# A new slot order for the encoder, and first norms dealt out over the experts' units

## Chip, core and metric

The kernel runs on one core of a Trainium2 chip. The metric is the device time of one execution in microseconds, lower is better.

## What is computed

Input x is 16 batches of 256 rows of 128 numbers, normalised row by row first (no weights). Two blocks work on that same input, and their results are added to x:

```
x = L0_attn_x
xn = _layernorm(x)
x = x + _L0_attn_ref(xn, ...) + _L0_ffn_ref(xn, ...)
```

`_L0_attn_ref` is an encoder of 4 layers with 16 heads of 8 numbers, causal, with a bias that grows with the distance (ALiBi):

```
for i in range(L):
    xn = layer_norm(x, ln1_w[i], ln1_b[i])
    x = x + mha(xn, mask, in_proj_w[i], in_proj_b[i], out_proj_w[i], out_proj_b[i])
    xn = layer_norm(x, ln2_w[i], ln2_b[i])
    h = jax.nn.gelu(xn @ ffn1_w[i].T + ffn1_b[i], approximate=False)
    x = x + (h @ ffn2_w[i].T + ffn2_b[i])
return layer_norm(x, final_w, final_b)
```

`_L0_ffn_ref` is one layer of attention over 8 heads, not causal, whose projections use fewer input columns for each later quarter of the rows (the "experts").

## The kernel before

A unit is one batch in one layer: 16 units of the experts (plan F), then 64 of the encoder (plan L). Each engine has its own queue, written out in Python from one list, `slot_steps`: the list gives the steps of a slot s, each with the unit it works on, and every engine picks those that are its own. In slot s of the encoder the scores of unit s are made and exponentiated, while the maxima of unit s + 1, the projections of s + 2, the output product and the hidden layer of s - 1 and the last product of s - 2 go on. Two slots are a round. Rounds 0 and 1 and the last ones are written out; those between run in loops on the engine, where a wait compares with a register. All order within an engine comes from this list, all order between engines from semaphores.

Steps of the encoder, by engine:

- TensorE: `xt` (transposes of the normed rows, L1030), `qk` (L1059), `v` (L1069), `max` 0 to 11 (scores for the row maxima, L1084, and their mask, L1088), `negt` (transposes of the maxima), `exp` 0 to 11 (scores again, L1118), `pv` 0 to 3 (L1141), `ot`, `at`, `op` (L1159), `xt2`, `f1` (L1170), `f2` (L1182).
- ScalarE: `xt+` (an Identity with scale and bias, L960), `y` (L967), `exp` (L974, and behind it a seed, L1003: a copy of the mask into the PSUM bank of the score two numbers on, for 8 of the 12), `at+` (L985), `xt2+` (L992), `gelu` (L999).
- VectorE: `ln` (statistics), `xn`, `v+`, `max` (a reduction for each, L815), `negt+`, `pv+`, `ot+`, `op+` (sum into the state, L877, and its statistics), `xn2`, `hi`, `f2+`, `end`.
- GpSimd: `rstd`, `rstd2` (powers, L579), `lo` (the low parts, L613, and their transfers to HBM, L626), `smaxp` (a part of the stacking for the maxima, L644), `xb`, `xb2`.
- SyncE: `hi>` (transfers of the high parts), `smax>`, `stack>`, `row>` (stacking), `w:` and `w=` (start and end of a weight load).

Queries and keys go to HBM in high and low parts and come back stacked in `qst`, `blocks` (for the maxima) and `qbd`, `kst` (for the scores). `exp` has two PSUM banks in turn. `blocks` also holds the experts' queries; before the encoder may use it, GpSimd clears it (L719), behind the last unit of the experts, and SyncE writes four bias rows (L524). `qbd["L"]` is cleared by GpSimd in four parts (L700), between the rounds of the experts.

The input is loaded in quarters. VectorE makes statistics of each quarter, GpSimd the deviations (L570), and VectorE the first norm of 4 batches at a time (L749, 8 instructions). `expert_rounds` calls the functions of `between` behind the first four parts of the experts. The steps named in `EARLY` are done for the encoder's first units before the experts' last slot: for this `steps` is called for rounds -2 and -1 (first slot) with `early=True`, and later again with `early=False`.

Of the kernel before, what the change touches and what calls it, by code (L numbers as in the profile page):

```python
# [27 lines left out]
P = 128  # L28
# [23 lines left out]
class Plan:  # L52
# [21 lines left out]
    def slot_steps(self, s, last_layer):  # L74
# [9 lines left out]
        if self.causal:  # L84
            end, end_rstd, end2, end_sum, store = (
                at(k, s - 2) if last_layer else [] for k in ("end", "end_rstd", "end+", "end_sum", "store"))
            return (
                at("xb", s - 1) + at("rstd", s + 3) + part("f2", s - 2, 0) + at("ln", s + 3)
                + part("exp", s, 0) + at("v+", s + 1) + at("w:v", s + 2)
                + part("exp", s, 1) + at("ot pv+", s - 1) + at("w=qk", s + 2) + part("f2", s - 2, 1)  # L90
                + at("w:w2 at+ ot+ at", s - 1)
                + part("exp", s, 2) + at("stack>", s + 1) + at("w=v", s + 2) + at("w=w2 w=w1", s - 1) + at("w:o", s)
                + at("xt", s + 2)
                + part("exp", s, 3) + at("op", s - 1) + at("hi>", s + 2) + at("row>", s + 1) + at("w=o", s)
                + at("f2+", s - 2) + end
                + part("exp", s, 4) + at("op+ xb2", s - 1) + part("max", s + 1, 0) + at("xt+", s + 2) + part("pv", s, 0)
                + part("max", s + 1, 1, 2)
                + part("exp", s, 5) + at("xn2", s - 1)
                + part("exp", s, 6) + part("max", s + 1, 3, 4) + at("smax>", s + 2) + at("w:qk", s + 3)
                + at("qk y", s + 2)  # L100
                + part("exp", s, 7) + at("xt2", s - 1) + part("max", s + 1, 5) + at("xt2+", s - 1) + at("hi", s + 2)
                + part("exp", s, 8) + part("max", s + 1, 6) + part("pv", s, 1) + part("max", s + 1, 7)
                + part("exp", s, 9) + at("rstd2", s - 1) + end_rstd + part("max", s + 1, 8, 9, 10)
                + part("exp", s, 10) + at("lo", s + 2) + part("max", s + 1, 11)
                + part("exp", s, 11) + part("gelu", s - 1, 0, 1) + part("f1", s - 1, 0) + at("negt negt+", s + 1)
                + part("f1", s - 1, 1) + part("pv", s, 2) + at("smaxp", s + 2) + end_sum + at("xn", s + 3)
                + end2 + part("pv", s, 3) + at("w:w1", s) + at("v", s + 2) + store)
        return (
                part("pv", s - 1, 2) + at("ln", s + 2) + at("stack> v", s + 1) + part("pv", s - 1, 3)
# [12 lines left out]
    def steps(self, n, last_layer=False, slots=(0, 1), early=None):  # L122


        for step, off, *k in sum((list(self.slot_steps(s, last_layer)) for s in slots), []):
            u = 2 * n + off
            if early is not None and early != (step in EARLY or step[0] == "w"):
                continue
            if not isinstance(n, int) or 0 <= u < self.units:
# [6 lines left out]
    "xt": 1, "qk": 0, "v": 3, "at": 2, "op": 4, "xt2": 1, "negt": 2, "f2": 1, "ot": 4, "f1": (0, 1)})  # L136
# [93 lines left out]
def expert_rounds(eng, experts, encoder, join, between=(None, None, None, None)):  # L230

    for k, (n, slots) in enumerate(((-1, (0,)), (-1, (1,)), (0, (0, 1)), (1, (0, 1)))):
        experts(n, slots=slots)
        if between[k] is not None:
            between[k]()
# [6 lines left out]
    experts(EXPERT.rounds - 1, slots=(1,))  # L242
    experts(EXPERT.rounds)
# [24 lines left out]
def build(nc, x_in, wa_l, wc_l, wa_f, wc_f, fin_w, rows_q, rows_k, rows_kf, seg_in, seg_out, out):  # L268
    with ExitStack() as ctx:
# [278 lines left out]
        def _(pool):  # L548
# [752 lines left out]
```

## Time and profile before

| | |
|---|---|
| median of 3 runs | 1554.06 us (1553.75 to 1554.81) |
| profiled execution, own time | 1555.07 us |
| its span, first to last instruction | 1553.0 us |
| mean granted TensorE clock | 0.973 |
| TensorE matmul busy | 1424.0 us, 92% |
| ScalarE busy | 1232.2 us, 79% |
| VectorE busy | 1069.0 us, 69% |
| GpSimd busy | 633.2 us, 41% |

Busy time is the union of an engine's instructions; waits, branches and the issue of transfers don't count. TensorE's share is an average over a start and an experts' part in which it is often idle, and the encoder's loop, in which it nearly never is. Matmuls are pipelined, so the start of one to the start of the next tells more than the duration of one.

### The profile page before, as it was taken

To read this page: it belongs to the slowest core of one execution; us is meant where nothing else is said; L and a number is where in the kernel's file an instruction comes from. 1 tells how busy PE (TensorE), PEld (TensorE's weight loads), DVE (VectorE), ACT (ScalarE), POOL (GpSimd) and SP (SyncE) were. 2 spreads that over 40 slices of the span, in tenths; PEclk is the share of its full clock that TensorE was granted. 3 is DMA by queue.
4 is the path that set the end of the run, shared out by engine and by line. 5 is a ranking of instruction groups with operands and counts; after the bars stand their busy time and mean duration, and the time that the engine had idled before them with its cause. 6 is when DMAs were issued, how large, how long until landed. Compare 5 with 4: busy or idle time off the path is not lost.

```text
span 1553.0 us, 39617 instructions
## 1 busy us (share of the span) xinstructions
PE 1424.0 (92%) x10720; PEld 934.6 (60%) x10720; DVE 1069.0 (69%) x2802; ACT 1232.2 (79%) x2181; POOL 633.2 (41%) x1087
## 2 busy tenths in 40 slices
PE   2779997599999999999999999999999999999995
PEld 2455554256666666666666666666666666666653
DVE  5677774366777777777777767777777777777762
ACT  3334454178899999999999989999999999999884
POOL 4444444333333333333333333333333345555443
PEclk9989997689999999999999999999999999999998
DMA  6324441244444454544444445444444455444430
GB/s 181 103 83 123 122 122 62 82 122 115 128 123 128 123 127 124 143 134 128 123 122 123 129 128 136 129 128 130 122 123 131 135 142 135 133 130 129 127 93 11
DMA packets 106534, 187.78 MB, mean 121 GB/s; under 512 B 20104, under 2 KB 72456, under 8 KB 106448
## 3 DMA queue, kind: packets, MB, share of 16 engines
q1 hardware_dynamic: 91632, 150.45, 34.9%
q0 software_dynamic: 14848, 36.72, 9.0%
q8 instruction: 20, 0.33, 0.1%
q14 instruction: 34, 0.28, 0.1%
HBM read 120.87 MB, written 65.01 MB: 120 GB/s over the span
## 4 chain that ended last, share of the span: by engine, by line
PE 65%; DVE 13%; issue 9%; DMA 5%; ACT 3%; POOL 3%; SPq 1%; DVEq 0%; POOLq 0%; ACTq 0%
PE pvp L1141 13%; DVE negm L815 10%; PE mxp L1084 10%; PE exp_ps L1118 9%; PE dense L1182 6%; PE mxp L1030 6%; PE mxp L1088 6%; PE dense L1059 4%; PE dense L1170 3%; DMA blocks<-split_L 3%; PE mxp L1069 2%; PE dense L1030 2%; PE mxp L1159 2%; PE mxp L1059 1%; DMA split_F<-lo 1%
## 5 line engine op out<-in xcount | busy, mean ns | idle before, releaser
L815 DVE TENSOR_REDUCE negm<-mxp 128x2 f32<-128x512 f32 x896 | 568.1, 685 | 58.1 <-PE mxp L1088 55.1
L974 ACT ACTIVATE probs<-exp_ps 128x512 f32<-128x512 f32 x896 | 514.5, 593 | 105.9 <-PE exp_ps L1118 99.0
L1118 PE MATMUL exp_ps<-qbd_l,kst_l 128*128 128x512 f32 x768 | 346.6, 479 | 14.1 <-ACT exp_ps L1003 10.5
L1084 PE MATMUL mxp<-blocks,qst 104*128 104x512 f32 x768 | 333.6, 466 | 6.1 <-DMA blocks<-split_L 5.5
L1003 ACT ACTIVATE exp_ps<-masktf 128x512 f32<-128x512 f32 x513 | 308.7, 602 | 22.1 <-POOL rest L671 5.8
L1088 PE MATMUL mxp<-maskb,identb 128*128 128x256 bf16 (+1 forms) x768 | 247.6, 322 | 0.0
L613 POOL TENSOR_TENSOR lo<-y,hi 128x512 fp32r<-128x512 f32 x80 | 102.6, 1282 | 268.2 <-DVE hi L790 268.2
L1141 PE MATMUL pvp<-probs,vst_l 128*32 128x256 f32 (+1 forms) x4096 | 207.3, 332 | 0.0
L1084 PEld LDWEIGHTS mxp<-blocks,qst 104*128 104x128 f32 x768 | 148.2, 193 | 48.2 <-issue 31.0
L1141 PEld LDWEIGHTS pvp<-probs,vst_l 128*32 128x32 f32 x4096 | 111.0, 109 | 95.1 <-issue 36.6
L1088 PEld LDWEIGHTS mxp<-maskb,identb 128*128 128x128 bf16 x768 | 75.1, 98 | 148.9 <-issue 133.3
L679 POOL TENSOR_TENSOR xb<-state,wc_l 128x128 f32<-128x128 f32 x128 | 55.8, 457 | 264.3 <-DVE state L877 264.3
L1118 PEld LDWEIGHTS exp_ps<-qbd_l,kst_l 128*128 128x128 f32 x768 | 140.3, 196 | 22.6 <-ACT probs L974 12.1
L1182 PE MATMUL dense<-wc_l,hid 128*128 128x128 f32 x1024 | 140.4, 279 | 1.7 <-ACT hid L999 1.6
L644 POOL DMA_DIRECT2D blocks<-split_L x128 | 68.5, 542 | 174.0 <-DVE negt L854 146.3
L1170 PE MATMUL dense<-xnt,wc_l 128*128 128x256 f32 x512 | 134.4, 387 | 0.7 <-ACT xnt L992 0.7
L1182 PEld LDWEIGHTS dense<-wc_l,hid 128*128 128x128 f32 x1024 | 124.1, 191 | 5.6 <-ACT hid L999 2.7
L783 DVE TENSOR_SCALAR xn<-state,mv,rstd 128x128 f32 (+1 forms) x288 | 92.3, 360 | 33.2 <-POOL rstd L579 33.2
L579 POOL TENSOR_TENSOR rstd<-veps,half 128x2 f32<-128x2 f32 x144 | 102.7, 713 | 12.0
L999 ACT ACTIVATE hid<-dense,wc_l 128x256 f32<-128x256 f32 x256 | 100.6, 475 | 3.6 <-PE dense L1170 2.8
L1170 PEld LDWEIGHTS dense<-xnt,wc_l 128*128 128x128 f32 x512 | 94.6, 195 | 12.3 <-ACT xnt L992 0.9
L626 POOL DMA_DIRECT2D split_L<-lo x128 | 78.5, 613 | 43.0 <-POOL lo L613 37.6
(99 smaller groups left out, 1922.6 us busy)
## 6 DMA issues: line engine op xcount, KB each, us to landing
split_L<-hi SPq DMA_DIRECT2D x256, 128.0 KB, 2.1
qst<-split_L SPq DMA_DIRECT2D x64, 384.0 KB
kst_l<-split_L SPq DMA_DIRECT2D x64, 384.0 KB
qbd_l<-split_L SPq DMA_DIRECT2D x256, 96.0 KB
split_L<-lo POOLq DMA_DIRECT2D x128, 128.0 KB, 2.3
blocks<-split_L POOLq DMA_DIRECT2D x128, 96.0 KB, 4.2
blocks<-split_L SPq DMA_DIRECT2D x128, 96.0 KB
split_F<-hi SPq DMA_DIRECT2D x64, 128.0 KB, 2.1
```

What stands on the lines that cost most here:

```text
L579: pool.tensor_tensor(rstd[:, k, s, :], veps[:, k, s, :], half[:, 0:NT], ALU.pow).then_inc(done, 1)
L613: pool.tensor_tensor(lo[:, s, :], y[:, s, :], hi[:, s, :].bitcast(F32), ALU.subtract)\
L815: dve.tensor_reduce(heads[:, g, first:first + count], bank[MAX_BANK + k % 3].rearrange("p (h t) -> p h t", h=count), AX.X, ALU.max, negate ...
L974: act.activation(probs[:, g, ch, :], exp_ps[:, k % 2, :], ACT.Exp, scale=plan.scale).then_inc(q.b_exp, 1)
L1003: act.activation(exp_ps[:, bank, :], masktf.rearrange("p h t -> p (h t)"), ACT.Copy)\
L1030: last = pe.transpose(out_bank[0:src.shape[1], k * width:(k + 1) * width], src, ident[:, :])
L1084: pe.matmul(o, qst[0:BIAS_END, g, qt * P:(qt + 1) * P], kbd[0:BIAS_END, first:first + count, g, 0:keys], start=True, stop=True, skip_group ...
L1088: last = pe.matmul(diagonal, identb[:, :], maskb[:, 0:count, :], start=False, stop=True, skip_group_check=True)
L1118: last = pe.matmul(o, kst[plan.name][:, s, g, kt * P:(kt + 1) * P], rhs, start=seeder not in ("ACT", "DVE"), stop=True, skip_group_check=True)
L1141: last = pe.matmul(pvp[32 * col:32 * col + 32, region * T + q0:(region + 1) * T], v, src, start=lead, stop=fin_, skip_group_check=True, ti ...
L1170: last = pe.matmul(o[:, (f % 2) * T:(f % 2 + 1) * T], wc["L"][:, C_W1 + f * P:C_W1 + (f + 1) * P], xnt[:, 1, s, :], start=True, stop=True)
L1182: last = pe.matmul(o[:, k * D:(k + 1) * D], hid[:, s, f, k * P:(k + 1) * P], wc["L"][:, C_W2 + f * D:C_W2 + (f + 1) * D], start=(f == 0), ...
```

## The change

It has four parts.

1. The list of the encoder's slot is written anew, with other PSUM banks for some steps. For ScalarE the order of a slot was exp 0, exp 1, at+, exp 2 to 4, xt+, exp 5, 6, y, exp 7, xt2+, exp 8 to 11, gelu; now it is xt+, exp 0, exp 1, at+, exp 2 to 5, y, exp 6, 7, xt2+, exp 8 to 11, gelu. For TensorE pv 3, v and xt open the slot, f2 0 stands behind exp 1, and pv 1 and 2 close the slot. For VectorE max 0 stands before op+, max 1 to 3 before hi and xn2. `lo` and `smaxp` are listed for unit s + 1 instead of s + 2.
2. The first norms of batches 4 to 15 become a step `first` of the experts' slot, in front of `ln`. The second half of the statistics moves behind the first slot, the second half of the deviations behind the early steps of the second.
3. `qbd["L"]` is cleared by ScalarE, in four copies with scale 0, before its first other work.
4. `blocks` is cleared as soon as the experts' last scores are made; VectorE no longer waits there for all experts' results, ScalarE waits for their last pv instead.

```diff
-                at("xb", s - 1) + at("rstd", s + 3) + part("f2", s - 2, 0) + at("ln", s + 3)
-                + part("exp", s, 0) + at("v+", s + 1) + at("w:v", s + 2)
-                + part("exp", s, 1) + at("ot pv+", s - 1) + at("w=qk", s + 2) + part("f2", s - 2, 1)
-                + at("w:w2 at+ ot+ at", s - 1)
-                + part("exp", s, 2) + at("stack>", s + 1) + at("w=v", s + 2) + at("w=w2 w=w1", s - 1) + at("w:o", s)
-                + at("xt", s + 2)
-                + part("exp", s, 3) + at("op", s - 1) + at("hi>", s + 2) + at("row>", s + 1) + at("w=o", s)
...
-                + part("exp", s, 10) + at("lo", s + 2) + part("max", s + 1, 11)
-                + part("exp", s, 11) + part("gelu", s - 1, 0, 1) + part("f1", s - 1, 0) + at("negt negt+", s + 1)
-                + part("f1", s - 1, 1) + part("pv", s, 2) + at("smaxp", s + 2) + end_sum + at("xn", s + 3)
-                + end2 + part("pv", s, 3) + at("w:w1", s) + at("v", s + 2) + store)
+                at("w:v", s + 2) + at("w:w1", s - 1) + at("v+", s + 1) + part("pv", s - 1, 3) + at("pv+", s - 1)
+                + at("v", s + 1) + at("xt+ xt", s + 2)
+                + part("exp", s, 0) + at("ln", s + 3) + at("ot+", s - 1)
+                + part("exp", s, 1) + part("f2", s - 2, 0) + at("stack>", s + 1) + at("w:w2 w=w1 xb ot", s - 1)
+                + part("f2", s - 2, 1) + at("at+", s - 1) + at("f2+", s - 2) + end + at("hi> w=v", s + 2)
+                + at("w=w2", s - 1) + at("w:qk", s + 3) + at("w:o", s)
+                + part("exp", s, 2) + at("at", s - 1)
+                + part("exp", s, 3) + part("max", s + 1, 0) + at("op+", s - 1) + at("lo", s + 1) + at("op", s - 1)
+                + part("exp", s, 4) + at("qk", s + 2) + part("max", s + 1, 1)
+                + part("exp", s, 5) + at("y", s + 2) + part("max", s + 1, 2, 3) + at("hi", s + 2)
+                + part("exp", s, 6) + at("xn2", s - 1) + part("max", s + 1, 4)
+                + part("exp", s, 7) + at("xt2+", s - 1) + part("max", s + 1, 5, 6) + part("pv", s, 0) + at("xt2", s - 1)
+                + part("exp", s, 8) + part("max", s + 1, 7)
+                + part("exp", s, 9) + part("max", s + 1, 8, 9, 10) + at("smaxp", s + 1)
+                + part("exp", s, 10) + part("max", s + 1, 11)
+                + part("exp", s, 11) + part("f1", s - 1, 0) + at("row>", s + 1) + at("w=qk", s + 3) + at("w=o", s)
+                + at("negt negt+", s + 1) + at("xb2", s - 1) + part("gelu", s - 1, 0) + part("f1", s - 1, 1)
+                + part("gelu", s - 1, 1) + part("pv", s, 1) + at("xn", s + 3) + end2 + part("pv", s, 2)
+                + at("rstd2", s - 1) + at("rstd", s + 3) + end_rstd + end_sum + at("smax>", s + 2) + store)
...
-    "xt": 1, "qk": 0, "v": 3, "at": 2, "op": 4, "xt2": 1, "negt": 2, "f2": 1, "ot": 4, "f1": (0, 1)})
+    "xt": 0, "qk": 1, "v": 3, "at": 0, "op": 4, "xt2": 1, "negt": 4, "f2": 3, "ot": 2, "f1": (0, 1)})
...
+    experts(-1, slots=(0,))
+    if first_done is not None:
+        first_done()
+    experts(-1, slots=(1,), early=True)
+    if projected is not None:
+        projected()
+    experts(-1, slots=(1,), early=False)
+    experts(0)
+    experts(1)
...
     experts(EXPERT.rounds - 1, slots=(1,))
+    if scored is not None:
+        scored()
     experts(EXPERT.rounds)
...
+            def clear_blocks():
+                pool.wait_ge(S["F"].b_s, EXPERT.exp_chunks * GROUPS * EXPERT.units)
+                pool.memset(blocks[0:ALIBI_ROW].bitcast(F32), 0.0).then_inc(s_cleared, 1)
...
+            def first_norm(b, quarter):
+
+                dve.wait_ge(s_rstd, quarter + 1)
+                for t in range(NT):
+                    r = b * NT + t
+                    last = dve.tensor_scalar(state[:, b, t, :], rest[:, b, t, :], mv_all[:, r, 0:1],
+                                             rstd_each[:, r, :], ALU.subtract, ALU.mult)
+                last.then_inc(s_norm, 1)
...
-            expert_rounds(dve, experts, encoder, join,
-                          (lambda: first_norm(1), lambda: dve.wait_ge(s_w, 16 * 3), second_half_of_statistics, second_half_of_norms))
-            dve.wait_ge(S["F"].c_done, BATCH)
+                dve.wait_ge(s_w, 16 * 3)
+
+            expert_rounds(dve, experts, encoder, join, first_done=second_half_of_statistics)
...
+            act.wait_ge(s_init, 5)
+            for k in range(4):
+                nothing = ident[0:ALIBI_ROW, :].unsqueeze(1).to_broadcast([ALIBI_ROW, ENCODER.heads, P])
+                part = qbd["L"][0:ALIBI_ROW, k // 2, 8 * (k % 2):8 * (k % 2) + 8, :].rearrange("p h (a t) -> p (h a) t", t=P)
+                act.activation(part, nothing, ACT.Copy, scale=0.0).then_inc(s_initv, 1)
...
-            act.wait_ge(S["F"].c_done, BATCH)
+            act.wait_ge(S["F"].b_pv, GROUPS * EXPERT.units)
```

## Rows read from the trace of the kernel before

**Rows 1.** Busy time by stretch, in the encoder's loop; columns as the second line says.

```profile
core 0: us, PE busy (x) PEld busy (x) DVE busy (x) ACT busy (x) POOL busy (x), PEclk, DMA share, GB/s
...
1000.00:1040.00 40.00, 39.56 (x321) 26.32 (x320) 28.29 (x76) 37.19 (x67) 15.16 (x28) 1.00 0.45 125
```

**Rows 2.** In order of time, VectorE: start us, us, engine, line, names [idle before].

```profile
411.20 0.42 DVE L877 TENSOR_TENSOR state<-mxp,xb 128x256 f32 x1 [1.49 <-PE mxp L1159]
...
1476.68 0.42 DVE L877 TENSOR_TENSOR state<-mxp,xb 128x256 f32<-128x256 f32 x1 [1.80 <-PE mxp L1159]
...
1496.75 0.42 DVE L877 TENSOR_TENSOR state<-mxp,xb 128x256 f32<-128x256 f32 x1 [1.78 <-PE mxp L1159]
```

**Rows 3.** In order of time, TensorE, end of one loop slot and start of the next.

```profile
1011.33 0.38 PE L1030 MATMUL mxp<-ident,negm 128*16 128x128 f32 x2 [0.15 <-DVE negm L815]
...
1012.50 1.24 PEld L1141 LDWEIGHTS pvp<-probs,vst_l 128*32 128x32 f32 x32 [0.33 <-issue]
...
1014.53 1.13 PE L1182 MATMUL dense<-wc_l,hid 128*128 128x128 f32 x8
...
1015.41 0.71 PE L1118 MATMUL exp_ps<-qbd_l,kst_l 128*128 128x512 f32 x2
```

**Rows 4.** In order of time, ScalarE, the same place.

```profile
1014.40 1.28 ACT L974 ACT_TABLE_LOAD   x1
...
1015.93 0.60 ACT L974 ACTIVATE probs<-exp_ps 128x512 f32<-128x512 f32 x1 [0.24 <-PE exp_ps L1118]
```

**Rows 5.** In order of time, TensorE and ScalarE, a slot written out behind the loop.

```profile
1471.33 0.72 PE L1118 MATMUL exp_ps<-qbd_l,kst_l 128*128 128x512 f32 x2
...
1471.89 1.28 ACT L974 ACT_TABLE_LOAD   x1 [1.59 <-PE exp_ps L1118]
...
1475.70 0.47 PE L1118 MATMUL exp_ps<-qbd_l,kst_l 128*128 128x512 f32 x1 [0.46 <-ACT exp_ps L1003]
```

**Rows 6.** In order of time, ScalarE alone, the last unit.

```profile
1537.73 0.56 ACT L992 ACTIVATE xnt<-dense,wc_l 128x256 f32<-128x256 f32 x1 [4.64 <-PE dense L1030]
1540.52 0.84 ACT L999 ACTIVATE hid<-dense,wc_l 128x256 f32<-128x256 f32 x2 [2.23 <-PE dense L1170]
```

**Rows 7.** In order of time, VectorE, the state's sum of the slot of rows 3.

```profile
1000.79 0.42 DVE L877 TENSOR_TENSOR state<-mxp,xb 128x256 f32 x1 [1.38 <-PE mxp L1159]
```

**Rows 8.** In order of time, VectorE, experts' units 3 and 6.

```profile
57.27 0.43 DVE L844 TENSOR_TENSOR xnt<-xnt,seg_rows 128x256 f32<-128x256 f32 x1 [0.21 <-ACT xnt L960]
...
112.17 0.42 DVE L844 TENSOR_TENSOR xnt<-xnt,seg_rows 128x256 f32<-128x256 f32 x1 [0.86 <-ACT xnt L960]
```

**Rows 9.** In order of time, norms between the rounds, and two ordinary slots.

```profile
99.82 7.71 DVE L749 TENSOR_SCALAR state<-rest,mv_all,rstd_all 128x128 f32<-128x128 f32 x16
...
188.13 0.25 DVE L774 BATCH_NORM_AGGREGATE mv<-stats 128x2 f32<-128x6 f32 x2
...
201.55 0.25 DVE L774 BATCH_NORM_AGGREGATE mv<-stats 128x2 f32<-128x6 f32 x2
...
202.15 0.23 POOL L577 TENSOR_SCALAR veps<-mv 128x2 f32<-128x2 f32 x1
```

**Rows 10.** In order of time, GpSimd, a quarter's deviations.

```profile
70.41 1.67 POOL L570 TENSOR_TENSOR rstd_all<-veps_all,half 128x8 f32<-128x8 f32 x1
```

**Rows 11.** Transfers by issuing line: times, KB each, median us to landing.

```profile
split_L<-lo POOLq DMA_DIRECT2D x128, 128.0 KB, 2.3
```

**Rows 12.** In order of time, ScalarE, its first step of the experts.

```profile
16.67 0.56 ACT L960 ACTIVATE xnt<-mxp,wa_f 128x256 f32<-128x256 f32 x1 [8.25 <-PE mxp L1030]
```

**Rows 13.** In order of time, from the experts to the encoder's first maximum.

```profile
260.22 1.30 POOL L613 TENSOR_TENSOR lo<-y,hi 128x512 fp32r<-128x512 f32 x1 [3.22 <-DVE hi L790]
...
262.11 1.21 POOL L626 DMA_DIRECT2D split_L<-lo  x2 [0.59 <-POOL lo L613]
...
281.65 3.51 POOL L719 MEMSET blocks<- 96x4096 f32 x1
...
285.18 2.49 SPq L524 DMA_DIRECT2D blocks<-kst_l  x4
...
292.94 0.80 PE L1084 MATMUL mxp<-blocks,qst 104*128 104x512 f32 x1 [1.62 <-DMA blocks<-split_L]
```

More of the change, by code:

```diff
@@ L95, in slot_steps @@
[L95 to L101, printed above, removed]
@@ L128, in steps @@
                 continue
+            if step == "first" and isinstance(n, int) and u < QUARTER:
+                continue
             if not isinstance(n, int) or 0 <= u < self.units:
@@ L227, in wait_for_projections, with expert_rounds @@
         eng.wait_ge(q.lo_parts[s], 16 * 2 * EXPERT.rounds)
[L230 to L235, printed above, removed]
+def expert_rounds(eng, experts, encoder, join, first_done=None, projected=None, scored=None):
+    experts(-1, slots=(0,))
[7 more added lines that the diff above has]
+    experts(1)
     with eng.Fori(2, EXPERT.rounds - 1) as n:
@@ L741, in statistics_of_quarter @@
                 last.then_inc(s_mv, 1)
-            def first_norm(k):
-                dve.wait_ge(s_rstd, k + 1)
-                for b in range(k * QUARTER, (k + 1) * QUARTER):
-                    for t in range(NT):
-                        r = b * NT + t
-                        last = dve.tensor_scalar(state[:, b, t, :], rest[:, b, t, :], mv_all[:, r, 0:1],
-                                                 rstd_all[:, r:r + 1], ALU.subtract, ALU.mult)
-                    last.then_inc(s_norm, 1)
+            rstd_each = rstd_all.rearrange("p (r k) -> p r k", k=1)
+            def first_norm(b, quarter):
[5 more added lines that the diff above has]
+                last.then_inc(s_norm, 1)
             def quarter_statistics(k):
@@ L759, in _ @@
             quarter_statistics(1)
-            first_norm(0)
+            for b in range(QUARTER):
+                first_norm(b, 0)
             dve.wait_ge(s_w_first, 16 * 2)
@@ L833, in steps @@
                     bt = u % BATCH if plan.causal else u
-                    if step == "ln":
+                    if step == "first":
+                        first_norm(u, 3 if not isinstance(u, int) or u >= 2 * QUARTER else u // QUARTER)
+                    elif step == "ln":
                         if plan.causal:
@@ L1214, in _ @@
             expert_rounds(pe, experts, encoder, lambda: wait_for_projections(pe, S["F"]),
-                          (None, others_loaded, None, None))
+                          projected=others_loaded)
             pe.wait_ge(s_ones, 1)
```

21 lines of the change are left out of this document (3 added, 18 removed).

## The prediction

> **What bounds the kernel now.** I read the busy time by stretch first, then one slot of the encoder's loop in order of time on each engine, then the waits, then the chain of waits at the places where it leaves TensorE. In the loop TensorE is busy 39.56 of 40 us at a granted clock of 1.00, and ScalarE 37.19 [rows 1]. So a slot is as long as TensorE's own list, and ScalarE is the one engine with almost nothing to spare.
>
> The sum of state that follows the attention comes once a slot on VectorE. From its fifth to its sixty-first occurrence, 56 slots, 1065.48 us pass: 19.03 us a slot. The next one, in the rounds written out after the loop, takes 20.07 [rows 2].
>
> That difference of 1.0 us explains what the change will do. In the loop ScalarE ends the gelu, loads the table for exp at 1014.40, in time in which it has nothing to do, and starts exp 0 at 1015.93, 0.52 us after TensorE began its product [rows 3, 4]. In the written-out rounds the load comes behind the wait for that product: product at 1471.33, load from 1471.89 to 1473.17. TensorE then has to wait for ScalarE's seeds before exp 3, for 0.46 us, which begins at 1475.70, 4.37 us after exp 0 [rows 5]. The reader is to see one thing: a table load that lies behind a wait is paid by TensorE, because exp 2 and exp 3 need the seeds that ScalarE writes after exp 0 and exp 1.
>
> **The change, part by part.**
>
> *ScalarE in the encoder's slot.* The new order puts xt+ (an Identity) between the gelu and exp 0. It waits for the transposes xt, which TensorE now does as the last thing before exp 0. An Identity after a gelu loads no table: the last unit's xnt at 1537.73 and its gelu at 1540.52 have no load between them [rows 6]. So nothing asks for exp's table until exp 0, and the load comes behind xt+. From the start of xt on TensorE: 0.5 until ScalarE can start (0.52 and 0.56 for the exps [rows 3 to 5]), 0.56 for xt+ [rows 6], 1.28 for the load [rows 4], so exp 0 starts 2.34 later. From exp 0 on ScalarE to exp 3 on TensorE it is 1475.70 - 1473.17 = 2.53 [rows 5]. Sum: 4.87 us from xt to exp 3.
>
> The page "ScalarE: Activation LUTs" of the Trainium skill (Table sets: the hidden batching unit) says that copy and identity are in every set, and the trace agrees with the missing load at 1540.52. Its section What ACT_TABLE_LOAD costs gives 2.66 us for a switch, drain included; here exp follows the load at once, so the sum takes 1.28, and by the page's figure a slot would be 1.4 us longer still.
>
> *TensorE's order.* What is left after exp 3 is read from the written-out slot: 20.07 - 4.37 = 15.70 us from exp 3 to the next exp 0. Off it goes the quarter f2 0, which moves between exp 1 and exp 2 and so covers part of the wait: 1015.41 - 1014.53 = 0.88 [rows 3]. The three groups of pv become two, since pv 1, 2 and 3 now stand together; a group's first weight load is preceded by 0.33 us of idle [rows 3], so between 0 and 0.33 goes off, and I take 0.3 because the new list has no other gap there. 15.70 - 0.88 - 0.30 = 14.52, and the new slot is 4.87 + 14.52 = 19.4 us.
>
> *VectorE's order.* Between the state's sum (op+) and the transposes of the maxima (negt) VectorE has 10.54 us in the old slot, 1000.79 to 1011.33, and negt still waits 0.15 for it [rows 3, 7]. Now max 0 comes before the sum and all other work stays behind it, in a slot in which the sum comes late, since it hangs on exp 3. Lower bound: nothing, TensorE's list is longer. Upper bound: VectorE is dense for the whole 10.54. Then exp 3 plus about 0.7 to the product, about 0.9 to the sum (both my estimates from one max and one product on a slot's list), 10.5 to negt, and from negt to the next xt 1.2 to the pv groups and 2.9 for three of them and v, estimated from the 1.17 and 2.03 us of rows 3 with half as much pv added: 4.87 + 16.2 = 21.1, which can't be quite so, as the 10.54 contains waiting. I take 0.1 for it, near the lower end: 19.5 us a slot.
>
> Against 19.03: 0.47 x 56 = +26.3 us. What was lost in single slots to late transfers (part of the 19.03) is hidden by the longer slot; that is in the comparison already. In about six written-out slots the load is late before and after: 6 x (19.5 - 20.1) = -3.6 us.
>
> *The first norms.* Over three slots the experts' units need 54.90 us (57.27 to 112.17) [rows 8], where an undisturbed slot has 13.42 (188.13 to 201.55) [rows 9]: 54.90 - 40.26 = 14.6 us, which come from two statistics, sixteen norms in 7.71 us and memsets of POOL that stand in front of everything. They go. The statistics move behind the first slot, where VectorE would wait for the second unit's deviation anyway. What comes instead: in twelve slots two norms before ln. Each costs 7.71 / 16 = 0.48 beside a busy POOL, so at most 0.96 a slot. POOL starts on the deviation at 202.15, VectorE's part is ready at 201.80 [rows 9]: 0.35 of it is covered. At most 0.6, at least nothing; POOL is only issuing then, so I take 0.3: +3.6 us. The two deviations of quarters, 1.67 us each and some 2.0 with their sum [rows 10], now stand between POOL's low parts and its stacking of unit 1: 4.0, of which the landing of those parts hides 2.3 [rows 11]: +1.7, bounds 0 and 4. Sum -14.6 + 3.6 + 1.7 = -9.3 us.
>
> *Clearing of the queries.* ScalarE does it in four copies before its first xt+, where it is idle for 8.25 us [rows 12]. Four times 2048 columns at 0.60 for 512 [rows 4] are 9.6 at most, which would be 1.4 late; nothing is the other end, and I take nothing, as a long copy has its fixed part once. Off POOL it frees time beside other waits.
>
> *Clearing of the blocks.* It goes from 281.65 to the end of the scores, in an idle POOL, and all behind it could begin 3.51 us earlier: SP's bias rows at 285.18, the stacking, the first maximum at 292.94 [rows 13]. But the step lo is now listed one slot later. For unit 0 it then falls outside the steps done ahead of the join (it ran at 260.22) and comes when POOL is free at 281.65: 1.30 for lo, its transfers issued by 3.10 after its start, and landed 2.3 later [rows 11, 13]. That is 287.05. Both queues' stacking waits for that, SP's too. Before, SP was through with the bias rows at 287.67 and the maximum came 5.27 later; now 287.05 + 5.27 = 292.3: -0.6 us, bounds -5 and +1.
>
> Sum: +26.3 - 3.6 - 9.3 - 0.6 = +12.8 us on the profiled execution's 1555.07 (span 1553.0 and 2.1 around it), which is 1.0 above the median of 1554.06. On the median: **1567 us**.
>
> **The rivals.**
>
> *The slot gets shorter.* If exp 0 can start within about 0.9 us of its product, exp 2 waits for nothing, and TensorE's list decides: 19.03 less 0.3 for pv, 0.15 for negt and some 0.1 for late transfers gives 18.5, 56 x -0.53 = -30, less 13.5: about 1511 us. This decides if the load comes before xt+ and before its wait. For it: in the loop the load at 1014.40 does stand ahead of a wait [rows 4]. Against it: that wait is for exp alone, and an Identity needs no load. Chance 0.1.
>
> *The load is early in every second slot.* A loop's body has two slots; if the load were put at the first activation of a body, even slots would hide it: mean (19.5 + 18.5) / 2 = 19.0, -1.7 - 13.5: about 1539 us. Against it: in the rows the load stands at the exp that needs it. Chance 0.07. The page "ScalarE activation tables: per-element evaluation and per-set limits" of the Trainium skill (Table sets in the compiler and the runtime) says that loads are placed per block, by the longest run, which is this case.
>
> *The late load is there but f2 covers it.* The slot is 18.95 to 19.25: then -4 to +12 and -13.5, 1537 to 1553 us. Chance 0.15. For it: 4.87 holds estimates of 0.1 to 0.2.
>
> *VectorE's chain decides.* 19.9 to 20.4 a slot, +49 to +77 less 13: 1590 to 1618 us. For it: negt waits for VectorE already. Chance 0.1.
>
> *My forecast*, a slot of 19.3 to 19.75: 1556 to 1581 us. Chance 0.58.
>
> **How the numbers follow.** The likeliest case gives 1567. Left out of the range are the shorter slot, the upper rival and the edge of the third: 1538 to 1583 holds about 0.8. A measurement here tells 0.2%, 3 us, from no change. Faster: 0.1 + 0.07 and most of the third, 0.27 in all; within 0.2%: 0.06; slower: 0.67.
>
> **What would show it.** ScalarE's queue in a loop slot: gelu, a wait of over 1 us, xnt, load, exp 0 more than 2 us after its product. Idle of TensorE before exp 2 and exp 3, ended by ScalarE's seeds. A slot of 19.5 by the state's sum. In the experts' part three slots of 13.5 where 18.3 stood. lo of the encoder's first unit after 281 less some 9. I am wrong if the load stands ahead of xnt, or if negt's wait grows past 0.5 us.

## The result and the profile after

The changed kernel takes **1705.4 us** (median of 4 runs, 1703.76 to 1705.68) where the kernel before takes 1553.9 (4 runs beside it, 1552.52 to 1554.81): a ratio of 1.097, 95% interval 1.096 to 1.099. The profiled execution has a span of 1701.8 us against 1553.0. The forecast was 1567, with a range of 1538 to 1583: the direction was right and the size was not. Between the two profiled spans 148.8 us were added where 12.8 were expected.

To find the place, I take the same windows of 40 us as in [rows 1], now of the changed kernel. One is in the middle of a layer, one at a layer's boundary, one in the last layer.

```profile
core 0: us, PE busy (x) PEld busy (x) DVE busy (x) ACT busy (x) POOL busy (x), PEclk, DMA share, GB/s
...
640.00:680.00 40.00, 33.06 (x252) 22.50 (x251) 20.63 (x58) 28.16 (x50) 12.44 (x23) 0.91 0.42 115
...
1000.00:1040.00 40.00, 37.95 (x314) 25.29 (x313) 27.62 (x73) 35.80 (x65) 15.29 (x30) 1.00 0.41 119
...
1360.00:1400.00 40.00, 26.27 (x173) 18.05 (x172) 18.26 (x53) 22.78 (x42) 13.23 (x24) 0.83 0.38 106
```

In the middle of a layer TensorE is busy 37.95 of 40 us, a little less than before. In the last layer it is 26.27. The granted clock is 0.91 and 0.83 in the two windows with less work, which is looked at below. The loss has places. The state's sum on VectorE, which is L881 now, dates them as in [rows 2]:

```profile
337.25 0.42 DVE L881 TENSOR_TENSOR state<-mxp,xb 128x256 f32<-128x256 f32 x1 [0.16 <-PE mxp L1163]
...
416.80 0.42 DVE L881 TENSOR_TENSOR state<-mxp,xb 128x256 f32 x1
...
1316.51 0.42 DVE L881 TENSOR_TENSOR state<-mxp,xb 128x256 f32 x1
...
1621.13 0.42 DVE L881 TENSOR_TENSOR state<-mxp,xb 128x256 f32<-128x256 f32 x1 [0.16 <-PE mxp L1163]
```

These are the 1st, 5th, 50th and 61st sums. Before, the 1st stood at 332.13, the 5th at 411.20, the 61st at 1476.68. The experts' 16th xt+ stands at 232.00 (231.83 before). So, in us:

| stretch | before | after | difference | forecast |
|---|---|---|---|---|
| start to the experts' 16th xt+ | 231.8 | 232.0 | +0.2 | -9.3 |
| from there to the first sum | 100.3 | 105.2 | +4.9 | -0.6 |
| 1st to 5th sum | 79.1 | 79.6 | +0.5 | in the last row |
| 5th to 61st sum, 56 slots | 1065.5 | 1204.3 | +138.8 | +26.3 |
| 61st sum to the end | 76.3 | 80.7 | +4.4 | -3.6 |

Within the 56 slots there are three kinds. Thirty-nine take 19.50 us on average (19.45 to 19.69). Six, two at each of three layer boundaries, take 25.0, 22.0, 24.8, 20.1, 25.2 and 22.1. The eleven of the last layer take 26.6 to 28.6, 304.6 us in all (1316.51 to 1621.13). Over all of them, against 19.03 a slot, that is +18 us for the ordinary ones, +25 for the six and +95 for the eleven. The forecast knew only the first kind.

**The ordinary slot is what was forecast.** TensorE and ScalarE in order of time, in the loop of the changed kernel:

```profile
1028.77 0.38 PE L1034 MATMUL dense<-ident,xn 128*128 128x128 f32 x2
1028.90 0.71 PE L1122 MATMUL exp_ps<-qbd_l,kst_l 128*128 128x512 f32 x2
...
1029.39 0.56 ACT L964 ACTIVATE xnt<-dense,wa_l 128x256 f32<-128x256 f32 x1 [1.39 <-PE dense L1034]
...
1029.97 1.28 ACT L978 ACT_TABLE_LOAD   x1
...
1031.27 0.60 ACT L978 ACTIVATE probs<-exp_ps 128x512 f32<-128x512 f32 x1
...
1032.55 0.50 PE L1122 MATMUL exp_ps<-qbd_l,kst_l 128*128 128x512 f32 x1 [0.27 <-ACT exp_ps L1007]
...
1033.70 0.50 PE L1122 MATMUL exp_ps<-qbd_l,kst_l 128*128 128x512 f32 x1 [0.43 <-ACT exp_ps L1007]
```

The load stands behind xt+ (the xnt at 1029.39), exp 0 on ScalarE starts 2.37 us after its product, and from xt to exp 3 it is 4.93 us (forecast 4.87). TensorE stands before exp 2 and exp 3 for ScalarE's seeds.

**In the last layer something else ends the slot.** VectorE, GpSimd, SyncE and TensorE in one slot of it, in order of time:

```profile
1355.19 0.58 DVE L905 TENSOR_SCALAR tmp<-state,mv,rstd 128x128 f32 x2
...
1355.95 0.74 POOL L612 TENSOR_TENSOR tmp<-tmp,fin 128x256 f32<-128x256 f32 x1 [7.39 <-DVE tmp L905]
1357.01 0.73 POOL L617 TENSOR_TENSOR fo<-tmp,rest 128x256 f32<-128x256 f32 x1 [0.31 <-POOL tmp L612]
...
1357.81 0.88 POOL L664 TENSOR_TENSOR xb<-state,wc_l 128x128 f32<-128x128 f32 x2
...
1358.64 1.28 POOL L621 TENSOR_TENSOR lo<-y,hi 128x512 fp32r<-128x512 f32 x1
...
1360.53 1.25 POOL L634 DMA_DIRECT2D split_L<-lo  x2 [0.60 <-POOL lo L621]
...
1363.38 0.33 SPq L426 DMA_DIRECT2D qst<-split_L  x1
...
1364.13 1.07 POOL L652 DMA_DIRECT2D blocks<-split_L  x2 [2.36 <-DMA split_L<-lo]
...
1369.17 0.79 PE L1088 MATMUL mxp<-blocks,qst 104*128 104x512 f32 x1 [6.10 <-DMA blocks<-split_L]
```

The reader is to see one queue. GpSimd stands 7.39 us at the final norm's weighting (L612, `end_sum`), which waits for VectorE's norm (L905), and VectorE gives that only behind the last maxima. `xb` and `lo` are queued behind it. `lo` starts at 1358.64, its parts land, both queues stack them, and the first maximum can start at 1369.17, with TensorE idle for 6.10. The maxima come behind that, the norm behind the maxima, and the circle is closed at 27 us. The medians of ten such circles are 12.2 us from the first maximum to negt, 2.1 to L612, 2.6 to `lo` and 10.4 to the next first maximum.

The lower clock is part of this loss and not its cause. While TensorE idles before the first maximum, the granted clock falls to the lower of its two levels (1.2 GHz): from 1366 to 1373 it is 0.51, from 1373 to 1393 it is 1.00. In the middle of a layer, with the clock at 1.00, the first maximum is 10.45 us ahead of negt, so the clock makes up to 1.8 of the 8 us that such a slot is longer. In experiment 2 below, where the idle time is gone, it is 1.00 from 1360 to 1400.

Before, `lo` ran ahead of the wait. GpSimd in the last layer of the kernel before:

```profile
1411.75 0.73 POOL L604 TENSOR_TENSOR tmp<-tmp,fin 128x256 f32<-128x256 f32 x1
...
1413.55 0.87 POOL L656 TENSOR_TENSOR xb<-state,wc_l 128x128 f32<-128x128 f32 x2
...
1423.79 1.28 POOL L613 TENSOR_TENSOR lo<-y,hi 128x512 fp32r<-128x512 f32 x1 [1.97 <-DVE hi L790]
```

This `lo` belongs to the unit after next and waits only for its own cast; the first maximum of its unit comes some 12.4 us behind it (median).

At a layer's boundary the place in GpSimd's queue is the same and the wait another:

```profile
641.41 0.57 SPq L454 DMA_DIRECT2D qbd_l<-negt  x1
642.47 0.87 POOL L664 TENSOR_TENSOR xb<-state,wc_l 128x128 f32<-128x128 f32 x2 [7.49 <-SPq L518]
643.30 1.27 POOL L621 TENSOR_TENSOR lo<-y,hi 128x512 fp32r<-128x512 f32 x1
...
653.99 0.80 PE L1088 MATMUL mxp<-blocks,qst 104*128 104x512 f32 x1 [4.50 <-DMA blocks<-split_L]
```

`xb` needs SyncE's word that the new output weights are there (`w=o`, L518), and SyncE gives it behind `row>` (L454), which waits for negt at the slot's end. `lo` stands behind `xb`.

### The profile page after: what moved, and what is told of

It reads as the page before. It is cut to its first block, busy times and chain, and to the rows that moved or that the text cites. A ratio compares the mean times of both kernels' runs of the same rounds, so it can differ in the third digit from the quotient of the medians.

```text
span 1701.8 us, 39755 instructions
## 1 busy us (share of the span) xinstructions
PE 1435.4 (84%) x10720; PEld 948.1 (56%) x10720; DVE 1055.5 (62%) x2802; ACT 1236.6 (73%) x2185; POOL 626.5 (37%) x1083
## 4 chain that ended last, share of the span: by engine, by line
DVE 28%; PE 26%; issue 19%; ACT 10%; DMA 8%; POOL 5%; DVEq 1%; SPq 1%; POOLq 1%; ACTq 0%
DVE negm L817 20%; PE pvp L1145 6%; DMA blocks<-split_L 4%; ACT probs L978 4%; ACT L978 4%; PE dense L1174 3%; PE exp_ps L1122 3%; PE mxp L1088 3%; DVE xn L785 2%; DMA split_L<-lo 2%; ACT exp_ps L1007 2%; PE mxp L1163 2%; PE mxp L1034 2%; PE mxp L1073 2%; PE mxp L1092 2%
## 5 line engine op out<-in xcount | busy, mean ns | idle before, releaser
L817 DVE TENSOR_REDUCE negm<-mxp 128x2 f32<-128x512 f32 x896 | 554.2, 680 | 251.0 <-PE mxp L1092 241.7
L1122 PE MATMUL exp_ps<-qbd_l,kst_l 128*128 128x512 f32 x768 | 368.4, 493 | 47.8 <-ACT exp_ps L1007 45.0
L1092 PE MATMUL mxp<-maskb,identb 128*128 128x256 bf16 (+1 forms) x768 | 251.8, 328 | 0.0
L1145 PE MATMUL pvp<-probs,vst_l 128*32 128x256 f32 (+1 forms) x4096 | 193.0, 329 | 0.0
L1122 PEld LDWEIGHTS exp_ps<-qbd_l,kst_l 128*128 128x128 f32 x768 | 148.8, 200 | 78.0 <-ACT exp_ps L1007 60.6
L1186 PE MATMUL mxp<-wc_l,hid 128*128 128x128 f32 x1024 | 139.6, 279 | 13.1 <-DVE vst_l L806 11.7
L1186 PEld LDWEIGHTS mxp<-wc_l,hid 128*128 128x128 f32 x1024 | 124.2, 191 | 38.3 <-issue 36.7
L806 DVE TENSOR_TENSOR vst_l<-mxp,wa_l 128x64 f32<-128x64 f32 x256 | 39.6, 217 | 159.6 <-PE mxp L1073 159.6
L785 DVE TENSOR_SCALAR xn<-state,mv,rstd 128x128 f32 (+1 forms) x288 | 100.7, 389 | 26.1 <-POOL rstd L587 26.1
L964 ACT ACTIVATE xnt<-dense,wa_l 128x256 f32<-128x256 f32 x64 | 36.1, 565 | 99.8 <-PE dense L1034 99.8
L587 POOL TENSOR_TENSOR rstd<-veps,half 128x2 f32<-128x2 f32 x144 | 102.9, 715 | 12.0
```

The source lines that it names most:

```text
L587: pool.tensor_tensor(rstd[:, k, s, :], veps[:, k, s, :], half[:, 0:NT], ALU.pow).then_inc(done, 1)
L785: last = dve.tensor_scalar(xn[:, k, s, t, :], source[:, t, :], mv[:, k, s, t, 0:1], rstd[:, k, s, t:t + 1], ALU.subtract, ALU.mult)
L817: dve.tensor_reduce(heads[:, g, first:first + count], bank[MAX_BANK + k % 3].rearrange("p (h t) -> p h t", h=count), AX.X, ALU.max, negate ...
L1092: last = pe.matmul(diagonal, identb[:, :], maskb[:, 0:count, :], start=False, stop=True, skip_group_check=True)
L1122: last = pe.matmul(o, kst[plan.name][:, s, g, kt * P:(kt + 1) * P], rhs, start=seeder not in ("ACT", "DVE"), stop=True, skip_group_check=True)
L1145: last = pe.matmul(pvp[32 * col:32 * col + 32, region * T + q0:(region + 1) * T], v, src, start=lead, stop=fin_, skip_group_check=True, ti ...
```

## The experiments

Ten kernels ran. Each is compared with the kernel before on its own chip; the medians of before were 1552.5 to 1554.9.

**1. The low parts back in their slot.** Alone the place of `lo` in the list:

```diff
-    ... + at("op+", s - 1) + at("lo", s + 1) + at("op", s - 1)
+    ... + at("op+", s - 1) + at("op", s - 1)
...
-    + at("rstd2", s - 1) + at("rstd", s + 3) + end_rstd + end_sum ...
+    + at("rstd2", s - 1) + at("rstd", s + 3) + at("lo", s + 2) + end_rstd + end_sum ...
```

> The changed kernel with one step of GpSimd's list moved: the low parts of a unit are made one slot earlier, right behind the deviations and ahead of the final norm's steps and of xb. Theory (the low parts' place in GpSimd's queue is the cause of nearly all of the loss): the last layer's slots fall from 27.6 to about 19.5 us (-100), the slow pairs at the layer boundaries from 25.0 and 22.0 to 19.5 (-22), the third slot behind the join -5, and the first maximum comes some 7 us earlier, as the first unit's low parts are again made ahead of the join: about 1570 us in all. Rival (SyncE's queue, with the row of maxima and the weight waits ahead of the stacking, sets the slow slots): they stay, 1695 to 1705 us.

Measured: 1619.3 us (1.041, 1.039 to 1.043). Every long slot is gone: boundaries and last layer take 20.3 us like all others, and the first maximum comes at 285.50 (291.13 in the changed kernel, 292.94 before). Only one written-out slot, the 60th, is still 22.0. So the place of `lo` makes the long slots. But the ordinary slot went from 19.50 to 20.3 (20.35 on the mean of the 56), which the expectation didn't have: 56 x 0.85 = 48 us, nearly all of the miss. VectorE in one slot of this run:

```profile
1015.60 0.42 DVE L881 TENSOR_TENSOR state<-mxp,xb 128x256 f32 x1
...
1018.75 0.42 DVE L792 CAST hi<-y 128x512 fp32r<-128x512 f32 x1
1019.08 1.56 DVE L785 TENSOR_SCALAR xn<-state,mv,rstd 128x128 f32 x2
1020.56 4.87 DVE L817 TENSOR_REDUCE negm<-mxp 128x2 f32<-128x512 f32 x8
...
1035.95 0.42 DVE L881 TENSOR_TENSOR state<-mxp,xb 128x256 f32 x1
```

**2. The final norm sooner.** `lo` stays where the change has it; the waits ahead of it go, in the last layer alone:

```diff
-    ... + at("smaxp", s + 1)
+    ... + at("smaxp", s + 1) + end_rstd
...
-    ... + part("max", s + 1, 2, 3) + at("hi", s + 2)
+    ... + part("max", s + 1, 2, 3) + at("hi", s + 2) + end2
...
-    ... + at("xn", s + 3) + end2 + part("pv", s, 2) + at("rstd2", s - 1) + at("rstd", s + 3) + end_rstd + end_sum ...
+    ... + at("xn", s + 3) + part("pv", s, 2) + at("rstd2", s - 1) + at("rstd", s + 3) + end_sum ...
```

> The changed kernel with only the last layer's final norm listed sooner: GpSimd's deviation behind its part of the stacking, VectorE's norm behind the cast hi and not behind the last maxima. Theory (in the last layer GpSimd stands at the weighting of the final norm until VectorE has finished the maxima, and xb and the low parts behind it come late): the last layer's slots go from 27.6 to 19.5-20.5 us, 1705 - 90 to 100 = 1605 to 1615 us; the layer boundaries keep their 25 us slots. Rival (SyncE's store or stacking order holds the last layer): no change, 1700 to 1705 us.

Measured: 1614.2 us (1.038, 1.036 to 1.040), 91 us below the changed kernel. The last layer's slots are 20.3, the boundaries keep theirs (24.8 and 22.1 at the first). SyncE's order was not touched, so it isn't what holds the last layer. A slot takes 20.3 there and 19.5 elsewhere, since the norm L905 now lies between the sum and negt:

```profile
1459.40 0.60 DVE L905 TENSOR_SCALAR tmp<-state,mv,rstd 128x128 f32 x2
1459.91 1.07 DVE L785 TENSOR_SCALAR xn<-state,mv,rstd 128x128 f32 x2
```

It adds 0.51 us ahead of xn2, and xn2 takes 1.07 where it has 0.73 in an ordinary slot of this run, with GpSimd's L612 beside it: together the 0.85.

**3. xb behind the low parts.**

```diff
-    + at("w:w2 w=w1 xb ot", s - 1) ... + at("lo", s + 1) + at("op", s - 1)
+    + at("w:w2 w=w1 ot", s - 1) ... + at("lo", s + 1) + at("xb", s - 1) + at("op", s - 1)
```

> The changed kernel with only GpSimd's bias addition xb moved behind the low parts. Theory (at a layer boundary xb waits 7.5 us for SyncE's word that the output weights are there, which SyncE gives only behind the row of maxima, and the low parts queue behind it): the slots of 25 and 22 us become 19.5, -22 us over three boundaries and -3 to -6 at the third slot, and in the last layer the low parts start 0.9 us sooner, -11 us: 1665 to 1675 us. Rival (the boundary slots are held by SyncE's own queue): only the -11 us of the last layer, 1695 us.

Measured: 1707.6 us (1.098, 1.096 to 1.100), no gain at all. In the total both the theory and the rival missed. The slots tell them apart: the boundary slots are 20.3 and 20.4 where 25.0 and 22.0 stood, so `xb`'s wait is their cause, and the last layer keeps 26.0 to 28.3. What ate the gain is again the ordinary slot, 20.34. VectorE and GpSimd in this run:

```profile
1042.97 0.42 DVE L792 CAST hi<-y 128x512 fp32r<-128x512 f32 x1
...
1043.31 1.56 DVE L785 TENSOR_SCALAR xn<-state,mv,rstd 128x128 f32 x2
...
1043.47 1.31 POOL L621 TENSOR_TENSOR lo<-y,hi 128x512 fp32r<-128x512 f32 x1
...
1044.79 4.87 DVE L817 TENSOR_REDUCE negm<-mxp 128x2 f32<-128x512 f32 x8
```

In the changed kernel xn2 takes 0.73 there (1038.83), since `xb` runs beside it and `lo` only from 1039.86 on, beside the maxima, which are not held up. Here the second instruction of xn2 ends with `lo`. A single one lasts up to 1.35 us in this run, against a median of 0.33. So `xb` ahead of `lo` does two things: it costs the boundaries, and it keeps `lo` off xn2.

**4. The experts' second slot in one piece.**

```diff
-    experts(-1, slots=(1,), early=True)
+    experts(-1, slots=(1,))
     if projected is not None:
         projected()
-    experts(-1, slots=(1,), early=False)
```

> The changed kernel with the experts' second slot given out in one piece again, the second half of the deviations behind it. Theory (given out in two pieces, SyncE's queue has the high parts of the second unit ahead of the stacking of the first, so the first maxima come at 45 us and not at 32): the slot of 21.7 us becomes 13.5, 1705 - 8 = 1697 us. Rival (the deviations on GpSimd make that slot long): it stays, or shows up one slot later, 1703 to 1706 us.

Measured: 1702.7 us (1.096, 1.093 to 1.098; 1699.9 to 1705.7), too near to tell by the time. By the trace the third slot went from 21.7 to 17.1 us, half of what the theory gave. The stacking of the first unit and its first maxima, in the changed kernel:

```profile
23.80 15.71 SPq L413 DMA_DIRECT2D split_F<-hi  x8
...
39.76 0.38 SPq L442 DMA_DIRECT2D kst_f<-split_F  x1
...
45.09 4.77 PE L1096 MATMUL mxp<-kst_f,blocks 127*128 127x256 f32 x16 [8.55 <-DMA blocks<-split_F]
```

SyncE issues the high parts of both units as one group of eight, because `hi>` is one of the early steps and `stack>` is not: the first unit's stacking waits for the second unit's projections. In one piece the stacking comes at 27.70 and the maxima start at 33.84. What is left of the long slot is the two deviations of quarters on GpSimd, 41.92 to 45.92, ahead of the third unit's own.

**5. xn2 before the cast.** Experiment 1, and VectorE's xn2 ahead of hi, so that GpSimd can't have `lo` beside it:

```diff
-    ... + at("hi", s + 2) + part("exp", s, 6) + at("xn2", s - 1) + part("max", s + 1, 4)
+    ... + at("xn2", s - 1) + at("hi", s + 2) + part("exp", s, 6) + part("max", s + 1, 4)
```

> The run with the low parts one slot earlier (1619 us), and on top VectorE's second norm xn2 listed before the cast hi instead of behind it. In that run every slot took 20.34 us where the changed kernel has 19.49, and xn2 took 1.56 us beside GpSimd's low parts where it takes 0.73 otherwise. Theory (the two hold each other up at SBUF, and VectorE's list from the state's sum to negt sets the slot): xn2 takes 0.6 again, the maxima follow at once, a slot is 19.5 us: 1619 - 57 x 0.86 = 1570 us. Rival (the slot is longer because xb now comes late, or because of GpSimd's transfers): slots stay at 20.3, 1615 to 1620 us.

Measured: 1560.4 us (1.0045, 1.003 to 1.006). xn2 takes 0.59, an ordinary slot 19.4 (19.33 and 19.41 in turn), and in the last layer too:

```profile
1022.50 0.59 DVE L785 TENSOR_SCALAR xn<-state,mv,rstd 128x128 f32 x2
```

The theory holds. The time is 10 us below the expectation, of which the slots give 5 (19.40 on the mean where 19.5 was expected); the rest I leave open. With `lo` back and xn2 undisturbed, the change is worth +0.45% and not +9.7%. xn2 took 0.73, 1.56 and 0.59 us: in the changed kernel, with `lo` beside it, and now. The page "SBUF — State Buffer" of the Trainium skill (Who interferes with whom) says that VectorE and GpSimd share one pair of ports as an exclusive lock, which a `tensor_scalar` such as this norm can take, and that the later one is blocked for the whole of the other's instruction. The traces agree, with up to 1.35 us for one norm of 0.33 beside a `lo` of 1.31.

**6. xt+ later.** Experiment 5, and ScalarE's xt+ behind exp 1:

```diff
-    + at("v", s + 1) + at("xt+ xt", s + 2) + part("exp", s, 0) ... + part("exp", s, 1) + part("f2", s - 2, 0)
+    + at("v", s + 1) + at("xt", s + 2) + part("exp", s, 0) ... + part("exp", s, 1) + at("xt+", s + 2) + part("f2", s - 2, 0)
```

> The same as the run with xn2 first, and on top ScalarE's xt+ listed behind exp 1 instead of ahead of exp 0. Theory (the table load stands behind xt+ and its wait, and costs the slot the time until exp 3): the load goes back between the gelu and exp 0's wait, exp 0 starts 0.5 us after its product, exp 2 and exp 3 wait for no seed, and a slot takes 18.4 to 18.9 us: 57 x 0.85 = 48 us below the run with xn2 first, about 1522 us. Rival (the load stays behind exp 0's wait, as in the slots written out behind the loop before): exp 3 gains only the 0.56 of xt+ and its wait, 19.0 us a slot, about 1543 us. Second rival (VectorE's list sets the slot): no change.

Measured: 1519.8 us (0.979, 0.977 to 0.981). An undisturbed slot takes 18.44, the mean of the 56 is 18.68. ScalarE and TensorE:

```profile
1003.93 1.28 ACT L978 ACT_TABLE_LOAD   x1
...
1004.80 0.71 PE L1122 MATMUL exp_ps<-qbd_l,kst_l 128*128 128x512 f32 x2
...
1005.31 0.60 ACT L978 ACTIVATE probs<-exp_ps 128x512 f32<-128x512 f32 x1
...
1007.94 0.48 PE L1122 MATMUL exp_ps<-qbd_l,kst_l 128*128 128x512 f32 x1
...
1019.28 0.10 PEld L1034 LDWEIGHTS mxp<-ident,negm 128*16 128x16 f32 x2 [0.53 <-DVE negm L817]
```

The load starts 0.87 us before the product, exp 0 follows 0.51 behind it, and exp 2 has no wait. Taking xt+, and with it the load, out of the way is worth 0.95 us in an undisturbed slot (19.39 to 18.44) and 0.72 on the mean of the 56, in part since some slots now wait for `blocks` to land (14 times between 400 and 1300, 5.7 us in all). The weight load ahead of negt waits about 0.5 us for VectorE, as it does in the kernel before (0.55).

**7. The old list, all else new.** The encoder's list and banks as before, the experts' part and the clearings as changed.

> The changed kernel with the encoder's slot list and banks of the kernel before; so only the experts' part, the clearing of the queries and of the blocks are new. Theory (the new list is all of the encoder's loss, and the low parts one slot later hold back the join): encoder slots as before, 18.9 us; the experts' part ends where it did (the slot of 21.7 us and 0.4 us a slot eat what the three short slots save), and the first maximum comes 7 to 9 us sooner, as the first unit's low parts are made ahead of it: 1554 - 8 = 1546 us, 1541 to 1551. Rival (the join or the experts' part is slower of itself): 1553 to 1560 us.

Measured: 1544.7 us (0.993, 0.991 to 0.996; 1539.7 to 1549.0). Slots as before (18.8, mean 19.05), and the first maximum at 282.71, 10.2 us sooner than before (2.2 of it because the experts' part ended sooner). So the clearing of the blocks is worth far more than 0.6 us when the low parts don't hold it back, and all of the encoder's loss is in the list.

**8. The deviations in two gaps.** The slots of experiment 4 in one piece for all engines but GpSimd, which makes one quarter's deviations in each of two slots, while its low parts land:

```diff
+    for n, slot in ((-1, 1), (0, 0)):
+        if projected is None:
+            experts(n, slots=(slot,))
...
+        else:
+            experts(n, slots=(slot,), early=True)
+            projected(slot)
+            experts(n, slots=(slot,), early=False)
+    experts(0, slots=(1,))
```

> The changed kernel with the experts' slots in one piece on all engines but GpSimd, and one quarter's deviations in each of two slots, put where GpSimd waits for its low parts to land. In the run in one piece the third slot was still 17.1 us, with both quarters' deviations (4.0 us) ahead of the third unit's deviation. Theory: the third slot takes 13.5 us, 3.6 less than in the run in one piece: 1699 us. Rival (the third slot is long for another reason, as the statistics): 17.1 stays, 1702 us.

Measured: 1690.1 us (1.087, 1.084 to 1.090). The third slot is 13.2 us, and the 16th unit's xt+ comes at 221.0 where it stood at 232.0; counted from the first xt+, 203.8 us for 212.1. The third slot is as expected. The time is 9 us below the expectation, of which the traces give 1.3 to the input's earlier landing (below); the rest I leave open.

**9. All mended.** Experiments 6 and 8 together.

> The run with xt+ later (1520 us), and on top the experts' slots in one piece with GpSimd's deviations in two gaps, which took the end of the experts' part from 232.0 to 221.0 us in its own run. Theory: the two don't touch: 1520 - 8 to 11 = 1510 us, 1506 to 1514. Rival (what is saved in the experts' part is lost again at the join): 1517 to 1521 us.

Measured: **1509.6 us** (0.971, 0.969 to 0.973). The two add up.

**10. The low parts late in the kernel before.** The counter-test: the old kernel with this part of the change alone, `lo` and the `smaxp` that stacks what `lo` sends.

```diff
-    at("xb", s - 1) + at("rstd", s + 3) ...
+    at("xb", s - 1) + at("lo smaxp", s + 1) + at("rstd", s + 3) ...
...
-    + part("exp", s, 10) + at("lo", s + 2) + part("max", s + 1, 11)
+    + part("exp", s, 10) + part("max", s + 1, 11)
...
-    ... + part("pv", s, 2) + at("smaxp", s + 2) + end_sum ...
+    ... + part("pv", s, 2) + end_sum ...
```

> The kernel before with one part of the change: the low parts and GpSimd's part of the stacking listed for unit s + 1, behind xb, instead of for s + 2 behind the cast. Theory (what stands ahead of the low parts in GpSimd's queue, the final norm in the last layer and xb's wait for the weights at the boundaries, becomes the slot's): the ordinary slots stay at 18.9, the twelve slots of the last layer become 25 to 27.5 us (+75 to +100) and two slots at each of three boundaries 3 to 6 us longer (+20): 1645 to 1680 us. Rival (the low parts late are harmless in the old order, as the first maximum comes behind the state's sum there): 1550 to 1565 us.

Measured: 1693.6 us (1.089, 1.086 to 1.091), 14 above the upper end of what was expected. The ordinary slots stay as before (median 18.9), one slot at each boundary takes 26.5 to 28.1, and those of the last layer 26.9 to 29.5. GpSimd and TensorE there:

```profile
1427.72 0.72 POOL L609 TENSOR_TENSOR fo<-tmp,rest 128x256 f32<-128x256 f32 x1 [0.32 <-POOL tmp L604]
1428.41 0.87 POOL L656 TENSOR_TENSOR xb<-state,wc_l 128x128 f32<-128x128 f32 x2
1429.24 1.27 POOL L613 TENSOR_TENSOR lo<-y,hi 128x512 fp32r<-128x512 f32 x1
...
1439.55 0.80 PE L1084 MATMUL mxp<-blocks,qst 104*128 104x512 f32 x1 [6.68 <-DMA blocks<-split_L]
```

It is the picture of the changed kernel's last layer, in the old order. Moving `lo` and `smaxp` is enough to make the long slots, and experiment 1 shows that moving `lo` back is enough to remove them. It isn't enough to remove the loss: that takes experiment 5, with xn2 out of `lo`'s way.

## Why the prediction was wrong

**The step that failed is "Clearing of the blocks".** It says "But the step lo is now listed one slot later" and follows that for unit 0 at the join alone. The same sentence holds for all 64 units. In each of them `lo` now stands behind end_rstd, end_sum and xb in GpSimd's queue instead of ahead of them, and each of these waits for something that comes at a slot's end. Nothing was priced for it: the sum has no term for GpSimd's queue in the encoder, and late transfers were put at nothing, as "hidden by the longer slot". TensorE's idle time before the maxima shows how far off that was, the kernel before first:

```profile
L1084 PE MATMUL mxp<-blocks,qst 104*128 104x512 f32 x768 | 333.6, 466 | 6.1 <-DMA blocks<-split_L 5.5 <-DVE negm L815 0.3
...
L1088 PE MATMUL mxp<-blocks,qst 104*128 104x512 f32 x768 | 333.6, 461 | 105.6 <-DMA blocks<-split_L 105.4
```

The late `lo` cost 22 us in the six boundary slots (139.3 - 6 x 19.50) and 90 us in the eleven (304.6 - 11 x 19.50), which is 112 of the 136 us that the forecast missed. There is more of the kind before the first sum and between the 61st and the 62nd (26.7 for 20.1). The rows of before would have shown that `lo` is issued well ahead of the first maximum there, and the list shows what is put in front of it; I read the list for ScalarE, TensorE and VectorE, and not for GpSimd.

**The slot on ScalarE and TensorE: right in size, in one link by luck.** Forecast 19.5, measured 19.50; load behind xt+, 4.93 us from xt to exp 3 for 4.87; waits before exp 2 and 3 as said. The changed kernel also shows the case itself that the prediction read off the last unit: the Identity at 1029.39 follows a gelu with no load between them, and the load took 1.28 us and not the larger price that the prediction mentions.

From exp 3 to the next xt the prediction took TensorE's own list (14.52 us) and gave VectorE 0.1. The traces show VectorE there. In ordinary slots (medians) the state's sum comes 1.64 us behind exp 3, negt 9.14 behind the sum, with VectorE busy for 8.70 of it, exp 0 is 3.95 behind negt, and exp 3 4.73 behind exp 0. In experiment 1 the 9.14 becomes 9.97 and in experiment 5 9.02, the other three stay the same within 0.01, and the slot follows, 20.3 and 19.4. So the slot goes by the path that the prediction gave as its upper bound, with its 1.6 to the sum, but 9.14 where it had 10.5. That TensorE's list came to the same length is luck.

Experiment 6 shows what the late load was worth, 0.95 us in an undisturbed slot. The first rival's condition, a load ahead of the wait, didn't hold in the change; where experiment 6 makes it hold, its slot comes out nearly as said, 18.44 undisturbed and 18.68 on the mean for 18.5. The rival with an early load in every second slot is refuted: the slots are all 19.45 to 19.69. So is the rival in which f2 covers the load (18.95 to 19.25).

**VectorE's order: the sign for it was a poor one.** negt waits 0.15 to 0.16, as before, and in experiments 1 and 3 as well, though there the slots of the rival "VectorE's chain decides" (19.9 to 20.4) came true, at 20.3, by 0.83 us more in one instruction group. A wait of over 0.5 us at negt, the sign that the prediction named, never showed.

**The first norms: forecast -9.3, measured -2.4** (from the first to the 16th xt+, 214.57 to 212.12). The three long slots did go: their 54.9 us became 40.3. The term for the norms: the nine slots from the 7th xt+ on took 0.41 us more each (13.71 for 13.30) where I had 0.3. But the split into early and late steps was priced as "+1.7" for GpSimd's deviations, and SyncE's queue was left out, where `stack>` got behind the next unit's `hi>`: the third slot took 21.7 where 13.1 stood, +8.6. Experiments 4 and 8 show 4.6 us of it for SyncE's order and 3.9 for the deviations.

**Clearing of the queries on ScalarE: nothing, as forecast.** The four copies took 7.3 us in all, where 9.6 was the upper end. The first product of TensorE starts at 15.91 before and at 15.91 again in experiments 5 and 6, which have the four copies. In the profiled execution after it starts at 18.52, as the input's second quarter landed later (VectorE's statistics at 11.26 for 8.69). In the profiled executions of the ten kernels that have the four copies this lies between 8.69 and 12.13, and in experiment 10, which doesn't have them, it is 9.19, so it is the loads and not the change.

**The join: first maximum forecast at 292.3, measured 291.13**, counted from an experts' part that ended at the same time. `lo` came at 280.61, as said. What took it back stands in the slot of the first sum, where TensorE idles 6.31 us before a first maximum at 335.14: there too `xb` (323.87) comes late and `lo` behind it, and with `xb` behind `lo` (experiment 3) the stretch to the first sum is 97.5 us and not 105.2. Without the late `lo` the first maximum comes at 282.71 (experiment 7).

## What to carry to other kernels

When a list orders several in-order queues, a moved step has to be followed in its own engine's queue for every unit and every stage: who stands ahead of it now, and what does that wait for at the slowest place (a boundary, the last layer)? A step that feeds transfers should stand ahead of everything that waits for a slot's end. And if an experiment removes a wait and gains nothing, compare the undisturbed slots before dropping the theory: here a second cost of the same size had come in.

## What the runs showed of the hardware

- A norm of 128x128 on VectorE takes 0.33 us, and up to 1.35 when GpSimd's `lo` (1.31) runs beside it. It goes the other way too: in experiment 5 the GpSimd power that meets xn2 (L587, at 1022.32) takes 1.14 us for 0.72, once in each of 45 loop slots. Reductions out of PSUM take 0.68 us each with `lo` beside them (changed kernel, from 1039.86) and without it.
- The table load costs 1.28 us and hardly more: the Identity of 0.56 starts at 1029.39, the load at 1029.97, exp 0 at 1031.27. From the Identity's end to exp 0 it is 1.31 us in every ordinary slot.
- GpSimd's stacking transfers need 4.4 us from issue to landing (its median on the page) where its low parts need 2.1. From the start of `lo` at 1358.64 to the first maximum at 1369.17 it is 10.5 us, which is how far ahead `lo` has to be.
- With TensorE idle for some 6 us in each slot of the last layer, its granted clock is 0.51 from 1366 to 1373; with the idle time gone (experiment 2) it is 1.00 there.
